# A graph layer's front: what is zeroed, by whom, and in what order ScalarE and VectorE work

## The edit

The zeros are written by one transfer over pairs 208 to 239, and by 25 of one pair each, at rows read from a new list `last_pair` that VectorE works out after the cell counts: 13 issued by SyncE and 12 by GpSimd, each in a loop after its step for node tile 2. An empty bucket gets a spare pair past the 240. ScalarE normalises tile 0 after it has copied the weight product, where it did so before; VectorE does the scales of tiles 0 and 1 before the counting; the copy into `pair_bucket` comes after group 1.

```diff
-        zero = carve(128, 8 * REC)
+        zero = carve(128, 2 * REC)
...
-        pair_v = records[0:NPAIR * PBLK, :].rearrange("(j b) (h w) -> j (b h) w", b=PBLK, h=2)
+        pair_v = records.rearrange("(j b) (h w) -> j (b h) w", b=PBLK, h=2)
+
+        def zero_last_pairs(eng, share, first, last):
+            eng.wait_ge(last_pair_set, 1)
+            eng.wait_ge(tail_zeroed, 16)
+            with eng.Fori(first, last) as i:
+                k = eng.value_load(last_pair[0:1, ds(i, 1)], min_val=0, max_val=NPAIR + NT - 1)
+                eng.dma_start(pair_v[ds(k, 1), :, :].rearrange("j p w -> p (j w)"), zero).then_inc(zeroed[share], 16)
...
+            sp.wait_ge(zero_set, 1)
+            sp.dma_start(pair_v[MIN_PAIRS:NPAIR, :, :].rearrange("j p w -> p j w"),
+                         zero.rearrange("p (o w) -> p o w", o=1).to_broadcast([128, NPAIR - MIN_PAIRS, 2 * REC])
+                         ).then_inc(tail_zeroed, 16)
...
-            def zero_part(t):
-                z0, z1 = zw * t // ZPARTS, zw * (t + 1) // ZPARTS
-                sp.dma_start(zero_v[:, z0:z1, :], zero.rearrange("p (o w) -> p o w", o=1).to_broadcast(
-                    [128, z1 - z0, 8 * REC])).then_inc(zeroed, 16)
-
             for t in range(FRONT):
-                if t < ZPARTS:
-                    zero_part(t)
                 turn_over(t)
+                if t == 2:
+                    zero_last_pairs(sp, 0, 0, ZSP)
...
                 node_part(t)
                 if t >= 1:
                     low_A(t - 1)
+                if t == 2:
+                    zero_last_pairs(pool, 1, ZSP, NT)
             pool.wait_ge(rows_set, 1)
-            pool.wait_ge(zeroed, 16 * ZPARTS)
+            pool.wait_ge(zeroed[0], 16 * ZSP)
+            pool.wait_ge(zeroed[1], 16 * (NT - ZSP))
...
             std(0)
             std(1)
-            normalise(0)
             act.wait_ge(m2T_done, 1)
...
             a.copy(q_upd[:, :], ps[:, 6, 0:KH]).then_inc(q_set, 1)
+            normalise(0)
...
+            scales(0)
+            scales(1)
             for a in range(NT):
                 last = v.tensor_scalar(hot[:, a, :], bucket_h, float(a), None, ALU.is_equal)
...
-            scales(0)
             statistics(2)
...
-            scales(1)
             statistics(3)
...
+            # total, pairs and ends are worked out here now, ahead of slot(0)
+            to_spare = small[0:1, 5, :]
+            link(v.scalar_tensor_tensor(to_spare, cols0[0:1, :], NPAIR + 1.0, ends[0:1, :], ALU.add, ALU.subtract))
+            link(v.scalar_tensor_tensor(to_spare, pairs[0:1, :], 0.0, to_spare, ALU.is_equal, ALU.mult))
+            v.scalar_tensor_tensor(last_pair[:, :], ends[0:1, :], -1.0, to_spare, ALU.add, ALU.add
+                                   ).then_inc(last_pair_set, 1)
             slot(0)
...
-            dve.wait_ge(buckets_counted, 1)
-            v.tensor_copy(pair_bucket[:, :], ps[0:1, 7, 0:NPAIR]).then_inc(order_done, 1)
-            dve.wait_ge(order_done, 1)
             v.tensor_copy(cols0, cols0).then_inc(rows_set, 1)
...
                 group(s)
                 if tile_after(s) is not None:
                     slot(tile_after(s))
+                if s == 1:
+                    dve.wait_ge(buckets_counted, 1)
+                    v.tensor_copy(pair_bucket[:, :], ps[0:1, 7, 0:NPAIR]).then_inc(order_done, 1)
+                    dve.wait_ge(order_done, 1)
```

More of the change, by code:

```diff
@@ L37, in gnn_layer_kernel @@
     NPAIR += -(NPAIR - 2 * RING) % UNROLL
+    MIN_PAIRS = -(-E // PAIR)
     NSLOT = 8
@@ L42, in gnn_layer_kernel @@
     XR = 6
-    ZPARTS = 10
+    ZSP = 13
     FRONT = 14
@@ L104, in gnn_layer_kernel @@
         pair_bucket = sb("pair_bucket", [1, NPAIR], i32)
+        last_pair = sb("last_pair", [1, NT], i32)
         block_row = sb("block_row", [128, NG, 4], i32)
@@ L235, in gnn_layer_kernel @@
         zero_set, iota_set, const_set = sem("zero_set"), sem("iota_set"), sem("const_set")
-        zeroed = sem("zeroed")
+        zeroed = [sem(f"zeroed{k}") for k in range(2)]
+        tail_zeroed, last_pair_set = sem("tail_zeroed"), sem("last_pair_set")
         chain = sem("chain")
@@ L776, in _ @@
             link(v.tensor_tensor_scan(place, not_first_g.rearrange("p a g -> p (a g)"), blocks, 0.0, ALU.mult, ALU.add))
+            _, pairs, ends, base = (small[:, k, :] for k in range(4))
+            total = small[:, 4, :]
+            link(v.tensor_copy(total, place_ag[:, :, NG - 1]))
+            link(v.tensor_scalar(pairs, total, 1.0 / PBLK, 0.5 - 0.5 / PBLK, ALU.mult, ALU.add))
+            link(v.tensor_scalar_add(pairs, pairs, ROUND))
+            link(v.tensor_scalar_add(pairs, pairs, -ROUND))
+            link(v.tensor_tensor_scan(ends, pairs, pairs, 0.0, ALU.add, ALU.max))
+            to_spare = small[0:1, 5, :]
[3 more added lines that the diff above has]
+                                   ).then_inc(last_pair_set, 1)
             slot(0)
@@ L808, in _ @@
             link(v.tensor_tensor(pos_f, run[:, 0, :], run[:, 2, :], ALU.add))
[L810 to L816, removed]
             link(v.tensor_tensor(base, ends, pairs, ALU.subtract))
@@ L855, in _ @@
             slot(13)
-            dve.wait_ge(buckets_counted, 1)
-            v.tensor_copy(pair_bucket[:, :], ps[0:1, 7, 0:NPAIR]).then_inc(order_done, 1)
-            dve.wait_ge(order_done, 1)
             v.tensor_copy(cols0, cols0).then_inc(rows_set, 1)
-            dve.wait_ge(zeroed, 16 * ZPARTS)
+            dve.wait_ge(tail_zeroed, 16)
+            dve.wait_ge(zeroed[0], 16 * ZSP)
+            dve.wait_ge(zeroed[1], 16 * (NT - ZSP))
             def finish_stage(s):
```

## The computation

```python
# x (3125, 256), src and dst (53125,), edge_attr (53125, 16); hidden width 512
h = relu(layernorm(x))
msg_input = concat([h[src], h[dst], edge_attr])       # per edge
messages = relu(msg_input @ mW1 + mb1) @ mW2 + mb2
aggregated = segment_sum(messages, src)               # per node
u = relu(concat([h, aggregated]) @ uW1 + ub1)
out = x + h + (u @ uW2 + ub2)
```

## Baseline

| | |
|---|---|
| time, median of 3 (lowest to highest) | 1346.79 us (1344.48 to 1347.44) |
| profiled execution, its own time | 1349.17 us |
| span of its profile | 1346.2 us |
| granted TensorE clock, mean | 0.97 |
| PE, DVE, ACT, POOL busy in the span | 91%, 83%, 57%, 53% |
| 46 to 180 us: PE, DVE, ACT, POOL busy | 102.08, 90.79, 45.69, 42.87 us |
| 46 to 180 us: granted clock, DMA share, GB/s | 0.85, 0.58, 191 |
| 180 to 270 us: PE, DVE busy; DMA share | 81.91, 88.90 us; 0.31 |

### One profiled run, no edit

How to read it: one execution, slowest core, us unless ns; L and a number is a source line. 1 busy time by engine, 2 the same in 40 slices (tenths; PEclk the granted TensorE clock), 3 DMA queues, 4 the chain that set the end, 5 groups by cost and what they waited for, 6 DMA issues and landing times.

```text
span 1346.2 us, 30008 instructions
## 1 busy us (share of the span) xinstructions
PE 1220.3 (91%) x6789; PEld 808.5 (60%) x6879; DVE 1120.7 (83%) x2196; ACT 765.6 (57%) x2101; POOL 707.2 (53%) x658
## 2 busy tenths in 40 slices
PE   1787779999984999999999999999999999879998
PEld 1343458888873555555555555555555555459998
DVE  7794679999993899999999999999999998745444
ACT  0232335555543777777777777777777776523332
POOL 1243217777777666666666666666666665500000
PEclk9888879999997999999999999999999999989999
DMA  4667313333332766666666666666666667756300
GB/s 125 225 212 251 115 55 126 117 130 118 118 98 84 202 186 192 194 193 193 193 190 193 185 200 193 192 193 189 195 192 195 192 196 176 153 160 177 110 22 27
DMA packets 122055, 217.29 MB, mean 161 GB/s; under 512 B 20125, under 2 KB 74772, under 8 KB 122010
## 3 DMA queue, kind: packets, MB, share of 16 engines
q0 software_dynamic: 43872, 141.28, 36.3%
q1 hardware_dynamic: 67462, 58.40, 15.0%
q10 hardware_dynamic: 10676, 17.05, 4.2%
HBM read 164.63 MB, written 51.89 MB: 161 GB/s over the span
## 4 chain that ended last, share of the span: by engine, by line
PE 58%; DVE 18%; DMA 15%; issue 4%; POOL 2%; DVEq 1%; ACT 1%; SPq 0%; ACTq 0%; another core or an unknown queue 0%; POOLq 0%
PE ps L1090 13%; PE ps L1100 12%; DMA rec<-records 8%; PE ps L1158 7%; DVE S L873 7%; PE ps L1092 5%; PE ps L1049 4%; PE ps L1103 3%; DMA xh_dram<-S 3%; PE ps L1149 3%; DVE mid L934 3%; PE ps L1104 3%; DMA U_dram<-selb 2%; DVE tiles L885 2%; PE ps L1079 2%
## 5 line engine op out<-in xcount | busy, mean ns | idle before, releaser
L486 POOL DMA_INDIRECT mid<-B_dram,rec x480 | 477.0, 994 | 270.5 <-issue 121.4
L1090 PE MATMUL ps<-A,selT 125*128 x960 | 407.1, 505 | 5.8 <-DVE mid L934 2.5
L934 DVE TENSOR_TENSOR mid<-ps,mid 128x512 f32<-128x512 f32 x480 | 323.6, 688 | 30.7 <-issue 10.6
L1090 PEld LDWEIGHTS ps<-A,selT 125*128 125x128 f32 x960 | 176.6, 190 | 165.2 <-issue 151.9
L1100 PE MATMUL ps<-hid,sel 128*125 128x512 f32 x480 | 258.8, 621 | 0.0
L627 ACT ACTIVATE hid<-mid 128x512 f32<-128x512 f32 x240 | 151.8, 633 | 164.8 <-DVE mid L934 164.8
L472 POOL DMA_INDIRECT records<-mid,block_row x114 | 155.2, 1361 | 71.8 <-DVE mid L866 42.9
L1049 PE MATMUL ps<-tiles,S 125*128 125x208 bf16 x1690 | 156.5, 254 | 17.2 <-issue 9.5
L629 ACT ACTIVATE hid_hi<-mid 128x512 fp32r<-128x512 f32 x240 | 151.4, 631 | 24.2 <-DVE mid L934 13.2
L941 DVE SCALAR_TENSOR_TENSOR hid_lo<-mid,hid_hi 128x512 fp32r<-128x512 f32 x240 | 164.3, 685 | 0.6 <-ACT hid_hi L629 0.4
L1049 PEld LDWEIGHTS ps<-tiles,S 125*128 125x128 bf16 x1690 | 150.2, 98 | 23.4 <-issue 23.0
(11 more groups left out here) (192 smaller groups left out, 1580.3 us busy)
## 6 DMA issues: line engine op xcount, KB each, us to landing
records<-S SPq DMA_DIRECT2D x10, 1584.0 KB, 12.7
rec<-records SPq DMA_DIRECT2D x240, 66.0 KB
mid<-B_dram,rec POOLq DMA_INDIRECT x480, 3.7
B_dram<-rec ACTq DMA_DIRECT2D x25, 250.0 KB
U_dram<-selb ACTq DMA_DIRECT2D x25, 250.0 KB
late<-U_dram SPq DMA_DIRECT2D x25, 250.0 KB
mid<-in_edge_attr_dram SPq DMA_DIRECT2D x28, 117.2 KB
late<-xh_dram SPq DMA_DIRECT2D x25, 125.0 KB
```

Of the source, the lines that this page charges most:

```text
L486: nc.gpsimd.indirect_dma_start(g[:, s, u, :], None, B_dram[:, :], bass.IndirectOffsetOnAxis(ap=rec_i[:, s, u, 0:1], axis=0)).then_inc(gath ...
L934: v.tensor_tensor(g[:, s, u, :], z_ps[:, u, :], g[:, s, u, :], ALU.add).then_inc(z_summed, 1)
L1090: mm(z_ps[:, u, :], selT[0:NP, b, u, :], A[:, ds(k, 1), n, :].rearrange("p t h -> p (t h)"), start=n == 0, stop=False)
```

## On the chip

Run time went down by 1.6%.

| | before | changed |
|---|---|---|
| time, median (lowest to highest), 4 runs each | 1347.12 us (1344.48 to 1350.66) | 1326.41 us (1324.63 to 1327.86) |
| ratio, 95% interval | | 0.9844 (0.9816 to 0.9872) |
| span of the profile | 1346.2 us | 1326.0 us |
| VectorE starts the first group of edges | 180.04 us | 156.33 us |
| TensorE starts it | 186.57 us | 163.71 us |

The time fell by 20.7 us. The front gave 22.9 us (TensorE's first group), the groups kept it (23.1 us at the first load), the pair loop gave 3.0 us back (755.5 us before, 758.5 us after), and the last stage took 160.2 and 160.1 us.

A forecast was written before the change was run, and what follows sets the result against it. The prediction took the front, up to 180 us, to be paced by its transfers, then by TensorE: 180 - 145 = 35 us, less about 12 us for the loops, is 23 us, giving 1323 us, 1308 to 1338 us in 8 of 10 cases.

The forecast's parts named there:

- Zeros pace the front through the DMA engines that all queues share: Up to 180 us: ten writes, 15.8 MB, share DMA engines with node-tile stores and loads; ScalarE waits 46.4 us for B.
- Nearly all waits for x would go: Front, VectorE: with about 3.9 MB of zeros written, nearly all of its 31.4 us of waits for loads of x go.
- GpSimd's loop, 2 to 2.5 us a turn and a stall of 10 to 15 us, half of the loop: Front: GpSimd's 12 turns take 25 to 30 us; half, 10 to 15 us, comes back as a stall.
- A start some 8 us earlier, with the 7.0 us wait for the cell counts gone: Start of the front: VectorE's 7.0 us wait behind TensorE's weight product goes; TensorE starts some 8 us earlier.
- TensorE would end the front near 145 us if the loops cost nothing: Front: TensorE, busy 102 us of 134 before the groups, ends near 145 us before the loops' cost is taken off.
- VectorE's 9.1 us wait for the count of buckets stands only in VectorE's sum, and TensorE's end of the front alone sets the gain: Before the groups: 9.1 us counted in VectorE's 47.5 us of waits; gain taken from TensorE's end, 180 to 145 us.
- What was gained stays: After the front: VectorE and TensorE are both nearly full, so the front's gain, 23 us, is kept.

## Afterwards

### Why the prediction was right, and where some of its steps were wrong

The kernel was forecast at 1323 us, between 1308 and 1338 us, faster with a chance of 0.92. It took 1326.41 us where it had taken 1347.12 us. The time came out near, but in part by luck: several terms missed, and a gain that had no term of its own made up for them.

**The main cause is two causes.** With the new zeroing alone the kernel took 1333.82 us, 13.7 us less by the ratio of 0.9898. With only the copy into `pair_bucket` moved behind the second group of edges it took 1339.42 us, 7.5 us less by the ratio of 0.9944. They add up to the measured 21 us. By the medians the zeroing is about two thirds of it, but the intervals, 7.1 to 20.5 us and 4.0 to 11.2 us, leave the shares open. The third part, ScalarE's and VectorE's other order at the start, is worth nothing that was measured: with it put back the kernel took 1326.34 us.

**Zeros pace the front through the DMA engines that all queues share: right.** ScalarE's wait for its stores of B fell from 46.4 to 9.2 us. Writing 12.4 MB of useless zeros again brought the time back to 1348.33 us, 23.7 us more, with the first group on TensorE at 188.19 us in the place of 163.71 us. (The 15.8 MB that the forecast gave for the ten writes are 16.2 MB, counted as the 3.9 MB of the new ones are.) The Trainium skill (DMA: Bandwidth & Descriptors, Queues, rings and completion order) says that a DMA engine takes turns between the queues by packets, and takes the descriptors of one queue in order. The trace shows the sharing, but no better lot for a queue without zeros: on the chain of waits before, SyncE's stores of x, behind the zeros on its own queue, took 10.1 to 11.2 us, and ScalarE's stores of U, on another queue and twice as large, 8.9 to 10.3 us. After, two of SyncE's stores of x on the chain took 2.7 and 5.3 us, and two of ScalarE's, of B, 6.4 and 5.5 us.

**Nearly all waits for x would go: wrong, 31.4 us became 17.9 us.** Two of the waits left, 4.9 and 8.8 us, come from the loops. SyncE's 13 turns from 63.99 us took 21.2 us, in which it issued no load of x; the tile held back by GpSimd's loop let its buffer for x go only at 97.40 us. With both loops moved behind the last tile of the front one wait for x of 7.1 us was left.

**GpSimd's loop, 2 to 2.5 us a turn and a stall of 10 to 15 us, half of the loop: the stall was right, its two factors were not.** Most of the turns took 1.48 us, and the twelve with one slow turn 18.1 us from the first issue to the end of the last, where 25 to 30 us were forecast. But ScalarE stood still for 15.2 us and TensorE for 12.9 us, well over half of that. What that costs in time is not settled. With the loops moved behind the last tile of the front the first group came 8.8 us earlier on TensorE, but loads of edges then waited behind SyncE's loop, the first load of `records` came no earlier, and the time, 1323.99 us, is not apart from the changed kernel's by the intervals. By the kernel with the bytes put back against the one with the old zeroing and the new order (1348.33 and 1336.23 us, as many bytes in both), the loops cost 13.6 us, 6 us more or less. So the bytes are worth about 24 us, and the loops that replace them take up to about half of that back.

**A start some 8 us earlier, with the 7.0 us wait for the cell counts gone: wrong.** The weight product did end earlier, but TensorE's next step also waits for the split pieces of the edge weights and the bias, and those are issued in eleven small transfers by SyncE, the first at 35.29 us, after VectorE's split. TensorE waited 14.1 us for them and VectorE 7.4 us for the counts. With the old start put back in the changed kernel that wait was 1.6 us, and the counting began at 42.85 in the place of 43.60 us: clearing the wait for the weight product had only uncovered the next one. TensorE began tile 0's first product with the weights 3.5 us earlier than before (46.38 for 49.91 us), but with the old start put back it began at 46.13 us. Each change alone brings it forward too (45.20 us with the old zeroing and the new order, 47.04 us with the new zeroing alone), so at this place the two don't add up.

**TensorE would end the front near 145 us if the loops cost nothing: wrong by 10 us.** With the loops behind the tiles it ended them and the count of buckets at 155.0 us. It was busy for 93.8 of the 109 us from 46 us on. A start 8 us earlier than 46 us and 102 us of work make 140 us, so the forecast's 145 us hold 5 us of waiting, which no row gives; the start stayed near 46 us, the work was 8 us less, and TensorE waited 15 us.

**VectorE's 9.1 us wait for the count of buckets stands only in VectorE's sum, and TensorE's end of the front alone sets the gain: this is the step that failed.** The wait was one half of a handover. TensorE ended its tiles and the count at 179.5 us; VectorE, which had waited for it, then built the first group in 6.5 us; and TensorE idled 7.1 us for that. With the copy moved alone VectorE had the first group ready before TensorE came, and TensorE's first group was 9.8 us earlier, 7.1 us of it the idle time. In the changed kernel VectorE was not quite in time, and TensorE still idled 1.8 us.

**So the forecast came out near because two misses cancel.** It took the end of TensorE's tiles from 180 to about 157 us (145 and a stall of 12), 23 us earlier; they ended at 179.5 and 161.9 us, 17.6 us earlier. The handover, which had no term there, shrank from 7.1 to 1.8 us and gave the missing 5.3 us: TensorE's first group came 22.9 us earlier.

**What was gained stays: right for the groups.** From TensorE's first group to the first load of `records` it was 244.0 us before and 243.7 us after. The pair loop took 3.0 us more; in the other kernels it took 754.9 to 761.2 us with no order that follows the changes, and why it varies stays open.

### What to carry to other kernels

A copy that is needed only much later should not stand in an engine's program ahead of the work that the next engine waits for: look for two waits back to back on two engines, each naming the other, since both go with one moved line. Bytes that nobody waits for still cost time where they share the DMA engines with stores and loads that pace the work: 12.4 MB cost 23.7 us. But replacing them by loops of small transfers with addresses from a register costs some 1.5 us a turn on an engine that others wait for. The place to try is one where that engine is idle and where nothing needed soon is issued behind it; the one other place tried here, behind the last tile of the front, only moved the wait to the loads of edges. When a wait is taken out, ask for each further thing that the same instruction waits for and when it lands.

### What the runs showed of the hardware that was not expected

A loop turn with a register load and the issue of one 66 KB transfer takes 1.48 us on GpSimd and 21.2 / 13 = 1.63 us on SyncE. GpSimd's turns were hardly held up while VectorE ran its scans: one of twelve took 2.70 us. Its additions were: the one of 107.88 us took 6.2 us, where others of this form took 0.7 us, while VectorE's product of 125x10625 elements ran for 6.1 us.

```profile
107.88 6.17 POOL L450 TENSOR_TENSOR S<-S,hid 125x256 f32<-125x256 f32 x1
```
```profile
107.33 6.14 DVE L820 TENSOR_TENSOR run_t<-run_t,hot_t 125x10625 f16<-125x10625 f16 x1
```

The Trainium skill (GPSIMD Engine Reference, Specifications) says that GpSimd shares its interfaces to SBUF with VectorE, and contends with VectorE instructions of two SBUF inputs as this one is; here the trace agrees, and so does that of the kernel before, where such an addition took 6.18 us beside the same product of 6.17 us.

The stall of TensorE costs more than its own 12.9 us. The stretches before, in and after it, by busy time and granted clock of the changed kernel (us, busy us of PE, PEld, DVE, ACT, POOL, then clock, DMA share, GB/s):

```profile
76.90:82.40 5.50, 5.50 (x27) 3.37 (x26) 5.40 (x6) 1.37 (x3) 1.61 (x3) 1.00 0.51 163
82.90:95.70 12.80, 0.00 (x1) 0.00 (x0) 6.68 (x8) 0.91 (x3) 7.13 (x9) 0.64 0.20 59
95.79:99.80 4.01, 4.01 (x6) 1.74 (x7) 0.00 (x0) 3.19 (x9) 1.92 (x3) 0.50 0.42 94
99.80:110.00 10.20, 10.20 (x50) 6.28 (x49) 6.48 (x4) 4.65 (x11) 5.61 (x4) 0.98 0.40 134
```

Full clock, 2.4 GHz, before the idle stretch, half, 1.2 GHz, after it: four products of 512 columns took 3.75 us, and 1.88 us once it was full again, so 1.9 us more for these alone. The Trainium skill (TensorE: Matmul & The Clock Gate, Part 1: The HAM clock gate) says that the throttled clock is the default and that activity releases it, as these rows show.
